# Experts in 128-slot tiles with Silu and sixteen held weights, and another order of the first loads

**Profiler page.** The page is one execution under the profiler, slowest core; times in us unless marked ns, Lnnn a source line. Parts: engine busy times, 40 slices in busy tenths (PEclk is TensorE's granted clock), DMA queues, the critical chain, the costliest instruction groups (busy, mean ns, idle before and its releaser), DMA issues. The chain is left out here.

```text
span 1867.6 us, 43975 instructions
## 1 busy us (share of the span) xinstructions
PE 1733.8 (93%) x14394; PEld 1509.4 (81%) x14394; DVE 1171.7 (63%) x2518; ACT 1084.4 (58%) x2735; POOL 815.3 (44%) x833
## 2 busy tenths in 40 slices
PE   4999999999999999999999999999997899995996
PEld 3888888888888888888888888888886788885885
DVE  4565656656665656565656656665654588873875
ACT  3666565656665666666565656665663667761332
POOL 0525252525344342525252525344351466662776
PEclk9999999999999999999999999999999899996998
DMA  3212121212212121212121212112120454533994
GB/s 125 69 33 71 35 72 36 76 31 69 51 48 60 39 68 31 69 36 71 35 72 34 77 32 70 51 48 60 39 68 28 131 177 133 151 116 96 282 286 145
DMA packets 125655, 150.46 MB, mean 81 GB/s; under 512 B 29504, under 2 KB 88393, under 8 KB 125136
## 3 DMA queue, kind: packets, MB, share of 16 engines
q1 hardware_dynamic: 117904, 135.98, 26.0%
q0 software_dynamic: 5632, 12.14, 1.9%
q10 hardware_dynamic: 1984, 0.92, 0.2%
HBM read 113.49 MB, written 37.04 MB: 81 GB/s over the span
## 5 line engine op out<-in xcount | busy, mean ns | idle before, releaser
L644 PE MATMUL s_bank<-ct,qu 128*128 128x258 f32 x3072 | 432.2, 290 | 14.1 <-DVE qu L518 9.7
L360 POOL TENSOR_TENSOR cs<-craw,cs 128x512 fp32r<-128x512 f32 x128 | 165.7, 1295 | 584.8 <-ACT cs L438 584.7
L644 PEld LDWEIGHTS s_bank<-ct,qu 128*128 128x128 f32 x3072 | 386.3, 190 | 41.4 <-issue 18.6
L449 ACT ACTIVATE prob<-s_bank,negmax 128x257 f32<-128x257 f32 x512 | 242.4, 476 | 304.7 <-DVE negmax L541 260.0
L644 PE MATMUL u_bank<-pt,cs 128*128 128x512 f32 x1536 | 379.1, 395 | 0.2 <-ACT pt L413 0.2
L541 DVE TENSOR_REDUCE negmax<-s_bank 128x1 f32<-128x257 f32 x512 | 210.5, 420 | 227.9 <-PE s_bank L644 227.8
L644 PEld LDWEIGHTS u_bank<-pt,cs 128*128 128x128 f32 x1536 | 280.1, 188 | 58.5 <-ACT pt L413 0.5
L365 POOL TENSOR_TENSOR prob<-prob,rinv 128x1024 f32<-128x1024 f32 x112 | 212.2, 1895 | 145.9 <-DVE rinv L545 145.9
L353 POOL TENSOR_TENSOR craw<-craw,clast 128x512 f32<-128x512 f32 x128 | 163.8, 1280 | 98.6 <-DMA craw<-in_ctx 98.2
L518 DVE TENSOR_TENSOR pt<-pt_bank,pt 128x512 fp32r<-128x512 f32 x256 | 172.9, 681 | 0.1
L537 DVE TENSOR_SCALAR u<-u_bank,c_last_group 128x512 f32<-128x512 f32 x128 | 96.1, 751 | 113.2 <-ACT u L432 113.1
(11 more groups left out here) (166 smaller groups left out, 2892.7 us busy)
## 6 DMA issues: line engine op xcount, KB each, us to landing
craw<-in_ctx SPq DMA_DIRECT2D x128, 256.0 KB, 2.6
clast<-in_ctx SPq DMA_DIRECT2D x128, 128.0 KB, 3.3
buf_d<-empty_rows SPq DMA_DIRECT2D x16, 642.5 KB, 6.0
w_expert<-in_w_gate SPq DMA_DIRECT2D x32, 256.0 KB, 2.9
w_expert<-in_w_up SPq DMA_DIRECT2D x32, 256.0 KB, 3.3
w_expert<-in_w_down SPq DMA_DIRECT2D x32, 256.0 KB, 4.4
rows_rest<-buf_d SPq DMA_DIRECT2D x32, 161.2 KB, 4.4
rows<-buf_d SPq DMA_DIRECT2D x32, 160.0 KB, 4.1
```

Source lines behind the costliest of these rows:

```text
L360: pool.tensor_tensor(cs[:, s, 1, :, :], craw[:, s, :, :], fp(cs[:, s, 0, :, :]), ALU.subtract).then_inc(c_split, 1)
L449: nc.scalar.activation(prob[:, b % 2, r, :], bank_of(("s", b, r))[:, 0:LK], ACT.Exp, bias=negmax[:, b % 2, r:r + 1], accum_out=rowsum[:, b ...
L644: mm = pe.matmul(out, w, m, start=first and i == 0, stop=last and i == len(terms) - 1)
```

**Starting point.**

| what | value |
|---|---|
| median of three runs | 1873.73 us (1871.03 to 1874.39) |
| the profiled execution's own time | 1869.45 us |
| its span, first to last instruction | 1867.6 us |
| mean granted TensorE clock | 0.982 |
| PE busy | 1733.8 us (93%) |
| DVE busy | 1171.7 us (63%) |
| ACT busy | 1084.4 us (58%) |
| POOL busy | 815.3 us (44%) |

**Task.**

```python
x = x + xattn(layernorm(x), ctx, ctx, W_Q, W_K, W_V, W_O)      # x (128, 32, 256), ctx (128, 257, 256), 16 heads of 64
x = x + attn(layernorm(x), Wq, bq, Wk, bk, Wv, bv, Wf, bf)     # 16 heads of 16, ALiBi, 32 tokens a batch
xt = x.reshape(4096, 256)
probs = softmax(xt @ w_router)                                 # 32 experts
top1, gate = argmax(probs), max(probs)
# slot = top1 * 160 + rank of the token in its expert; ranks from 160 on are dropped
buf[slot] = xt                                                 # 32 experts x 160 slots
y = (silu(buf @ w_gate) * (buf @ w_up)) @ w_down               # per expert, 256 x 256 each
out = xt + where(accepted, y[slot] * gate, 0)
```

**Change tried.** In prepare, tokens are the first load of ACT's queue and `c_last` the second; SP's list loads `w_q`, `w_k`, the context of the first two batches, and then `w_o` and `w_v`. `w_k` is turned last, two pairs of heads to a bank, four banks. `w_o` is split by POOL at the beginning of cross_attention. In self_attention, rounds 0 to 15 each load the weights of one expert, in one transfer of 768 KB (6 KB a partition) from an array that the host lays out by expert. In experts, each expert has a tile of its first 128 slots, and the 32 remaining slots of four experts share another; a row is loaded whole; gating uses the Silu function of ACT; DVE scales the result and adds the residual in one instruction; POOL scatters 128 rows at a time. Weights of sixteen experts are held; those of experts 16 to 31 are loaded four experts at a time. The loops over experts are written out.

```diff
-NS = 4
+
+NW, EG = 16, 4
...
+            sp.dma_start(wq_raw[:, 1, :], ins["wq"]).then_inc(wq_in, 16)
+            sp.dma_start(wk[:, :], ins["wk"]).then_inc(wk_in, 16)
+            for b in range(2):
+                sp.dma_start(clast[:, b, :], ctx_rows[b:b + 1, LM * D:LK * D].partition_broadcast(P)).then_inc(c_in[b], 16)
+                sp.dma_start(craw[:, b, :, :].rearrange("p c d -> p (c d)"),
+                             ctx_rows[b:b + 1, 0:LM * D].rearrange("b (p n) -> (b p) n", p=P)).then_inc(c_in[b], 16)
+            sp.dma_start(wo_raw[:, 1, :].rearrange("p (j n) -> p j n", n=D),
+                         ins["wo"].rearrange("(j p) n -> p j n", p=P)).then_inc(late_in, 16)
+            sp.dma_start(wv[:, :], ins["wv"]).then_inc(late_in, 16)
...
+            nc.scalar.dma_start(x_in[:, :, :], x_rows[0]).then_inc(x_ld, 16)
             nc.scalar.dma_start(cx[:, :], ins["ctx"][:, LM, :]).then_inc(cx_in, 16)
-            nc.scalar.dma_start(x_in[:, :, :], x_rows[0]).then_inc(x_ld, 16)
             act.wait_ge(cx_turned, 1)
             nc.scalar.activation(cxt[:, :, :].rearrange("p c b -> p (c b)"), c_ps[:, 0:KC * NB], ACT.Copy)
-            for p in range(NP):
-                act.wait_ge(wk_turned, p + 1)
-                nc.scalar.activation(wkt[:, 0, p, :], wk_ps[p % 2][:, 0:D], ACT.Copy).then_inc(wk_hi, 1)
-            act.wait_ge(w_in[0], 16)
-            nc.scalar.activation(wq[:, 0, :], stage[:, 0, :], ACT.Copy, scale=DK ** -0.5).then_inc(w_hi, 1)
+            act.wait_ge(wq_in, 16)
+            nc.scalar.activation(wq[:, 0, :], wq_raw[:, 1, :], ACT.Copy, scale=DK ** -0.5).then_inc(wq_hi, 1)
             act.wait_ge(x_turned, 1)
             nc.scalar.activation(xnt[:, 0], x_ps[:, :], ACT.Copy).then_inc(xnt_hi, 1)
-            act.wait_ge(w_in[2], 16)
-            nc.scalar.activation(wo[:, 0, :], stage[:, 2, :], ACT.Copy).then_inc(w_hi, 1)
+            for n in range(NP // PP):
+                act.wait_ge(wk_turned, n + 1)
+                nc.scalar.activation(wkt[:, 0, n * PP:(n + 1) * PP, :].rearrange("p a d -> p (a d)"), wk_ps[n][:, :], ACT.Copy).then_inc(wk_hi, 1)
...
-            for p in range(NP):
-                dve.wait_ge(wk_hi, p + 1)
-                dve.tensor_tensor(wkt[:, 1, p, :], wk_ps[p % 2][:, 0:D], fp(wkt[:, 0, p, :]), ALU.subtract).then_inc(wk_lo, 1)
-            for n, (w, i, k) in enumerate(((wq, 0, DK ** -0.5), (wo, 2, 1.0))):
-                dve.wait_ge(w_hi, n + 1)
-                dve.scalar_tensor_tensor(out=w[:, 1, :], in0=stage[:, i, :], scalar=k, in1=fp(w[:, 0, :]),
-                                         op0=ALU.mult, op1=ALU.subtract)
-                if n == 0:
-                    dve.wait_ge(xnt_hi, 1)
-                    dve.tensor_tensor(xnt[:, 1].rearrange("p c t -> p (c t)"), x_ps[:, :],
-                                      fp(xnt[:, 0]).rearrange("p c t -> p (c t)"), ALU.subtract)
+            dve.wait_ge(wq_hi, 1)
+            dve.scalar_tensor_tensor(out=wq[:, 1, :], in0=wq_raw[:, 1, :], scalar=DK ** -0.5, in1=fp(wq[:, 0, :]),
+                                     op0=ALU.mult, op1=ALU.subtract)
+            dve.wait_ge(xnt_hi, 1)
+            dve.tensor_tensor(xnt[:, 1].rearrange("p c t -> p (c t)"), x_ps[:, :],
+                              fp(xnt[:, 0]).rearrange("p c t -> p (c t)"), ALU.subtract)
+            for n in range(NP // PP):
+                dve.wait_ge(wk_hi, n + 1)
+                dve.tensor_tensor(wkt[:, 1, n * PP:(n + 1) * PP, :].rearrange("p a d -> p (a d)"), wk_ps[n][:, :],
+                                  fp(wkt[:, 0, n * PP:(n + 1) * PP, :]).rearrange("p a d -> p (a d)"), ALU.subtract)
...
+            pool.wait_ge(late_in, 16 * 2)
+            pool.tensor_copy(wo[:, 0, :], wo_raw[:, 1, :]).then_inc(wo_split, 1)
+            pool.wait_ge(wo_split, 1)
+            pool.tensor_tensor(wo[:, 1, :], wo_raw[:, 1, :], fp(wo[:, 0, :]), ALU.subtract).then_inc(wo_split, 1)
...
+            pe.wait_ge(wo_split, 2)
+            pe.wait_ge(late_in, 16 * 2)
...
-                if 0 <= r < NS:
-                    load_expert(nc.sync, ins, w_expert, we_in, r)
+                if 0 <= r < NW:
+                    load_experts(nc.sync, ins, w_expert, we_in, r)
...
-def load_expert(engine, ins, w_expert, we_in, e):
-
-    for n, name in enumerate(("w_gate", "w_up", "w_down")):
-        engine.dma_start(w_expert[n][:, e % NS].rearrange("p c n -> p (c n)"),
-                         ins[name][e].rearrange("(p c) n -> p (c n)", c=KC)).then_inc(we_in[e % NS], 16)
+def load_experts(engine, ins, w_expert, we_in, e):
+
+    engine.dma_start(w_expert[:, e % NW].rearrange("p w c n -> p (w c n)"), ins["w_ffn"][e].rearrange("p w c n -> p (w c n)")
+                     ).then_inc(we_in[e // EG % (NW // EG)], 16)
...
+        REST = CAP - P
+        NR, NB2, NY = 6, 8, 4
...
+            def load_rest(i):
+                if i >= 2:
+                    sp.wait_ge(y_ok, rest_of(i - 2) + 1)
+                    sp.wait_ge(idx_ok, rest_of(i - 2) + 1)
+                for k in range(EG):
+                    sp.dma_start(rest[k * REST:(k + 1) * REST, i % 2, :], buf[i * EG + k, P:CAP, :]).then_inc(t_in[i % 2], 16)
+
+            def load_rows(e):
+                if e >= NR:
+                    sp.wait_ge(y_ok, tile_of(e - NR) + 1)
+                    sp.wait_ge(idx_ok, tile_of(e - NR) + 1)
+                sp.dma_start(rows[:, e % NR, :], buf[e, 0:P, :]).then_inc(r_in[e % NR], 16)
+                load_rows(e)
+                if e % EG == 0:
+                    load_rest(e // EG)
+                i = e // EG - 2 + NW // EG
+                if e % EG == 2 and NW // EG <= i < GROUPS:
+                    sp.wait_ge(y_full, rest_of(i - NW // EG) + 1)
+                    for k in range(EG):
+                        load_experts(nc.sync, ins, w, w_in, i * EG + k)
...
+            def scatter(n, row, loaded, count):
+                s = n % NY
+                pool.wait_ge(loaded, count)
+                if n >= NY:
+                    pool.wait_ge(y_out[s], 16 * (n // NY))
+                pool.tensor_copy(idx[:, s, :], row[:, TOK:RW]).then_inc(idx_ok, 1)
+                pool.wait_ge(idx_ok, n + 1)
+                pool.wait_ge(y_ok, n + 1)
+                pool.indirect_dma_start(out=out_rows, out_offset=bass.IndirectOffsetOnAxis(ap=idx[:, s, :], axis=0),
+                                        in_=y[:, s, :], in_offset=None, bounds_check=T - 1, oob_is_err=False).then_inc(y_out[s], 16)
...
+                nc.scalar.activation(bt[:, e % NB2, :, 0:P], bt_b[e % 2][:, 0:KC * P].rearrange("p (c n) -> p c n", c=KC), ACT.Copy).then_inc(bt_ok, 1)
...
+                nc.scalar.activation(gated[:, e % 4].rearrange("p c n -> p (c n)"), g_b[e % 2][:, 0:KC * CAP], ACT.Silu).then_inc(gate_ok, 1)
...
+                dve.tensor_tensor(act_t[:, s], u_b[e % 2][:, 0:KC * CAP].rearrange("p (c n) -> p c n", c=KC), gated[:, e % 4], ALU.mult).then_inc(act_ok, 1)
...
+                dve.scalar_tensor_tensor(out=y[:, n % NY, :], in0=y_b[n % 2][:, 0:D], scalar=row[:, GATE:TOK], in1=row[:, D:2 * D],
+                                         op0=ALU.mult, op1=ALU.add).then_inc(y_ok, 1)
...
+            def turn(e):
+                i, k = e // EG, e % EG
+                pe.wait_ge(r_in[e % NR], 16 * (e // NR + 1))
+                if e >= 2:
+                    pe.wait_ge(bt_ok, copied(e - 2))
+                for c in range(KC):
+                    mm = pe.transpose(bt_b[e % 2][:, c * P:(c + 1) * P], rows[:, e % NR, c:D:KC], ident[:, :])
+                if k == 0:
+                    pe.wait_ge(t_in[i % 2], 16 * EG * (i // 2 + 1))
+                    for c in range(KC):
+                        mm = pe.transpose(bt_b[e % 2][:, (KC + c) * P:(KC + c + 1) * P], rest[:, i % 2, c:D:KC], ident[:, :])
...
+            def down(e):
+                n = tile_of(e)
                 pe.wait_ge(act_ok, e + 1)
+                if n >= 2:
+                    pe.wait_ge(y_ok, n - 1)
+                for f in range(KC):
+                    mm = pe.matmul(y_b[n % 2][:, 0:D], act_t[:, e % NB2, f, 0:P], w[:, e % NW, 2, f, :], start=(f == 0), stop=(f == KC - 1))
                 mm.then_inc(y_full, 1)
 
+            def down_rest(i):
+                n = rest_of(i)
+                pe.wait_ge(y_ok, n - 1)
+                for f in range(KC):
+                    for k in range(EG):
+                        e = i * EG + k
+                        mm = pe.matmul(y_b[n % 2][k * REST:(k + 1) * REST, 0:D], act_t[:, e % NB2, f, P:CAP], w[:, e % NW, 2, f, :],
+                                       start=(f == 0), stop=(f == KC - 1))
+                mm.then_inc(y_full, 1)
...
+            for e in range(EXPERTS):
+                down(e)
+                if e % EG == EG - 1:
+                    down_rest(e // EG)
                 if e + 3 < EXPERTS:
+                    turn(e + 3)
                 if e + 2 < EXPERTS:
+                    gate_up(e + 2)
...
```

(63 more changed lines are left out.)

215 lines of the change are left out of this document (77 added, 138 removed).

**Outcome.** Faster: a run takes 1.4% less time than it did.

The changed kernel takes 1848.02 us (median of four runs, 1841.85 to 1850.87) beside 1873.72 of the kernel before: the ratio is 0.9861, with a 95% interval of 0.9833 to 0.9889. The forecast was 1848.6. The profiled execution took 1850.87, its span 1849.1, which is 18.5 us shorter than the span before. By the medians the change gave 25.7 us where the forecast had 25.1; by the two profiled executions it gave 18.6. The total was right, but by misses of opposite sign; the stages show them.

The account below looks back on a forecast made before the run. PE was taken to bound self attention and experts, and to wait for preparation in the opening. Terms -11.0 + 13.2 + 0.7 - 21.4 + 0.5 - 7.1 = -25.1 us took the median 1873.73 to 1848.6; range 1832 to 1866.

Parts of the forecast that it names:

- Beginning: Opening up to PE's first context turn: PE starts at 19.75 instead of 30.70, -11.0 us, bounds -8 to -13.
- the order of steps that the prediction rebuilt: Opening: `c_last` lands at 9.3, then its turn and copy, `w_q` split, x, `w_k` work; attention begins at 18.3.
- its cover: Cross attention's start: POOL's `w_o` split, about 21 to 31, costs nothing before POOL's next duty at 40; cover 9 us.
- Weights in self attention: Self attention: 11 rounds with a load beside a scatter cost 1.2 us each, +13.2 us, bounds +3 to +21.
- I take the rows' mean: Self attention: each loaded round costs the mean of two `token_row` waits in the earlier trace, 2.4 / 2 = 1.2 us.
- Head, steady experts, tail: Expert stage: head +0.7 us, first down to last gate and up -21.4, tail after it -7.1.
- the bursts: Experts: four weight loads issued at once delay the rows queued behind them; charged +0.5 us, up to 8.
- Weights free: Self attention: the weight loads cost only 0.3 us a round, -10, total 1839 us; chance 0.14.
- Transfers bound the experts: Experts: a group's transfers take 16.5 us against PE's 14.7, +6.6, total 1855 us; chance 0.12.
- Quarters in a row: Experts: remainder instructions on PE's column quarters run one after another, +19, total 1867.6 us; chance 0.07.
- The scatter suffers three times as much: Self attention: scattered rows wait for 6 KB instead of 2 KB pieces, +57 instead of +13, total 1893 us; chance 0.05.
- Copy and Silu evict each other's table: Experts: ACT makes two table loads an expert, +6 (1855 us), at the upper bound +108 (1956 us); chance 0.03.

**Why the prediction was right, and where it was not.**

**Beginning: right.** -12.4 for -11.0, within its bounds, by the order of steps that the prediction rebuilt. `x_in` came far sooner than let (3.85 instead of 6.7), but `c_last` decided. POOL's split of `w_o` took 1.91 + 4.59 us inside its cover.

**Cross attention: missed.** The forecast had no term for it and got -9.4. The list of edits contained the cause (eight ACT copies became four, one went to POOL), but I counted these instructions only for their time; the run with five copies shows that their number ahead of the loop counts.

**Weights in self attention: the mechanism right, the size wrong.** The prediction named the wait (a transfer delays the scatter, ACT's norm waits for the slot, PE for `token_row`) and priced it at 11 x 1.2 = +13.2, at most +21. It came to +29.1. The step that failed is "I take the rows' mean, since the transfer's bytes and place stay". The rows were those of three loads; with three, the stage would have cost 272.39 - 256.38 = +16.0, close to the term. One load cost 286.42 - 256.38 = +30.0 beside the same kernel. I had counted the 0.9 us of SP that the single issue frees as nothing or a gain. Of the +29.1, waits are 19.9 (27.6 against 7.7), where the forecast had 13.2; the other 9.1 are the lower clock in three rounds, for which the forecast had no term, and which the rows that it used could not show, since those rounds of before ran at 1.00.

**Head, steady experts, tail: nearly right.** Steady 113.43 us for 109.5 + 0.5; most of the rest is the bursts, priced at 0.5 us with a bound of 8, which came to about 4. The tail's -7.1 became -6.9. The head was 2.1 us better than thought: the first down began 12.18 us behind SP's first issue.

**The rivals.** *Weights free* did not happen in this place, but does in the other. *Transfers bound the experts* held only for the two pauses behind the bursts. *Quarters in a row* did not happen. *The scatter suffers three times as much*: a scatter's landing went from 4.2 to 7.2, not as far as 4.2 + 5.7, and its cause, the 6 KB pieces, is refuted by the run with 2 KB. *Copy and Silu evict each other's table* did not happen: the kernel after has one table load more, 1.28 us at the head of the experts. This agrees with the Trainium skill ("ScalarE: Activation LUTs", Table sets: the hidden batching unit), by which copy is in every set.

So the total of -25.1 stands on errors that mostly cancel: +15.9 in self attention and 3.5 in the steady experts and the tail, against -9.4 in cross attention and -3.5 in the opening and the head. What is left, 6.6 us, is hidden by the choice of executions: the two profiled ones lie 18.6 us apart, the medians 25.7, and on another chip the medians are 20.8 apart. The range was earned, the closeness was luck.

**What to carry to other kernels.**

A load that is "hidden" must be placed by what else uses the DMA engines then: 768 KB in each of 15 rounds cost nothing in the gap behind the store of v and some 30 us just ahead of a scatter on whose landing PE hangs. A price read from a trace holds for the shape that it was read from; when the number of transfers changes, the time at which all later ones are issued changes too. After any edit, look at the stages that it did not touch: a changed number of instructions ahead of a loop moved a stage of 1400 us by 8 us.

**What the runs showed of the hardware that I had not expected.**

- Five instructions added ahead of ACT's loop made the first exponential of each turn 1.09 us late (cross attention 1408.25 us); with 21 the delay was gone (1397.68). The late exponential stands 1.45 to 1.65 us behind the start of an 8 KB instruction transfer; with 21 copies such transfers fell from 72 to 3.
- One transfer of 768 KB ahead of a scatter delayed its landing more (7.2 us at the median) than three of 256 KB (5.9), whether in pieces of 6 KB or of 2 KB (7.0).
- Some waits of 2 us in a full round were followed by some 7 us at a granted clock of half, which cost PE 9.1 us in the stage; another wait of 2.38 us in the same stage (the turn at 1570.4) was not.
